# GAT edge scores: the folded matrix of 8 columns as the weights, the turned rows as the stream

## The diff under test

The two operands of the score product change places: the 8 columns of the folded matrix are loaded as weights, and the 128 turned rows are streamed. The product stands in `ps_s` as 8 partitions (heads) by 128 columns (edges). ScalarE copies it to `s_rows` after the copy of the values. One step later TensorE turns it back with a plain fp32 matmul (`s_rows` as the weights, an identity of 8x8 streamed) into `ps_d`, and VectorE adds `part_s` to that. VectorE and TensorE run one step more at the end, and `part_s` has four buffers in place of two.

```diff
-            part_s = f.sb("part_s", [P, 2, H])
+            part_s, s_rows = f.sb("part_s", [P, 4, H]), f.sb("s_rows", [H, 2, P])
+            s_copied, s_turned = f.sem("s_copied"), f.sem("s_turned")
 ...
 # VectorE
-                        nc.vector.tensor_reduce(part_s[:, b, :], v3, X, ALU.add).then_inc(reduced, 1)
-                        dve.wait_ge(reduced, t.m + 1)
-                        dve.wait_ge(s_done, t.m + 1)
-                        nc.vector.tensor_tensor(out, ps_s[:, 0:H], part_s[:, b, :], ALU.add).then_inc(s_read, 1)
-            tiles(dve, ET, 1, step)
+                        nc.vector.tensor_reduce(part_s[:, t.slot(4), :], v3, X, ALU.add).then_inc(reduced, 1)
+                t = t.back(1)
+                if not attention and t.exists(ET):
+                    dve.wait_ge(reduced, t.m + 1)
+                    dve.wait_ge(s_turned, t.m + 1)
+                    nc.vector.tensor_tensor(scores[:, bass.ts(t.m, H)], ps_d[:, 0:H], part_s[:, t.slot(4), :], ALU.add).then_inc(s_read, 1)
+            tiles(dve, ET, 1 if attention else 2, step)
 ...
 # ScalarE
                     nc.scalar.activation(values[:, bass.ts(t.m, D)], ps_v[:], ACT.Copy).then_inc(v_read, 1)
+                    if not attention:
+                        act.wait_ge(s_done, t.m + 1)
+                        if t.reuses(2):
+                            act.wait_ge(s_turned, t.m - 1)
+                        nc.scalar.activation(s_rows[:, b, :], ps_s[0:H, 0:P], ACT.Copy).then_inc(s_copied, 1)
 ...
 # TensorE
                         if t.reuses(1):
-                            pe.wait_ge(s_read, t.m)
+                            pe.wait_ge(s_copied, t.m)
                         for k in range(KC):
                             for j, (xp, wp) in enumerate(((hi, dhi), (hi, dlo), (lo, dhi))):
-                                mm = pe.matmul(ps_s[:, 0:H], xp["k"][:, bass.ts(k, P)], wp[:, bass.ts(k, H)],
+                                mm = pe.matmul(ps_s[0:H, 0:P], wp[:, bass.ts(k, H)], xp["k"][:, bass.ts(k, P)],
                                                start=k == 0 and j == 0, stop=k == KC - 1 and j == 2)
                         mm.then_inc(s_done, 1)
-            tiles(pe, ET, 1, step)
+                t = t.back(1)
+                if not attention and t.exists(ET):
+                    pe.wait_ge(s_copied, t.m + 1)
+                    if t.reuses(1):
+                        pe.wait_ge(s_read, t.m)
+                    pe.matmul(ps_d[:, 0:H], s_rows[:, t.slot(2), :], s.ident[0:H, 0:H], start=True, stop=True).then_inc(s_turned, 1)
+            tiles(pe, ET, 1 if attention else 2, step)
```

## What the kernel has to compute

```python
h = (x @ W.T).reshape(n, 8, 64)
h_src = h[src]
e_src = jnp.einsum('ehd,hd->eh', h_src, a_src)
e_dst = jnp.einsum('ehd,hd->eh', h[dst], a_dst)
e = jax.nn.leaky_relu(e_src + e_dst, 0.2)
# ... gain by edge type and weight, softmax over the edges of a node
msg = h_src * alpha[:, :, None]
```

## The kernel as it stood

| | |
|---|---|
| median of 3 runs | 2662.58 us (2661.98 to 2664.06) |
| profiled execution | 2660.44 us, span 2658.7 us |
| TensorE matmuls (PE), share of span | 83% |
| TensorE weight loads (PEld) | 65% |
| VectorE (DVE) | 62% |
| ScalarE (ACT) | 45% |
| GpSimd (POOL) | 45% |
| mean granted TensorE clock | 0.905 of full |
| score product of the GAT layer | 480 matmuls of 128x8, first at 1569.4 us, last at 1762.4 us |

### One profiled run, no edit

How to read it: one execution, slowest core, us unless ns; L and a number is a source line. 1 busy time by engine, 2 the same in 40 slices (tenths; PEclk the granted TensorE clock), 3 DMA queues, 4 the chain that set the end, 5 groups by cost and what they waited for, 6 DMA issues and landing times. The chain is left out here.

```text
span 2658.7 us, 41768 instructions
## 1 busy us (share of the span) xinstructions
PE 2200.2 (83%) x10740; PEld 1715.2 (65%) x10740; DVE 1660.9 (62%) x4519; ACT 1190.1 (45%) x2587; POOL 1209.5 (45%) x1030
## 2 busy tenths in 40 slices
PE   4469959996999995996999859967567489999675
PEld 3347748885888884774777658855222178888554
DVE  8768859996223224553899835559699833233297
ACT  3123348996222222333899823324477632222155
POOL 3545327764445550003888645400799622112165
PEclk8689979998999997997999979979899889999855
DMA  2153347785555552115799643323799831211144
GB/s 90 7 175 123 107 151 246 244 246 189 175 177 170 175 183 88 64 59 167 213 267 263 184 141 105 107 69 138 253 362 361 312 118 57 62 55 56 64 164 145
DMA packets 212729, 420.76 MB, mean 158 GB/s; under 512 B 47100, under 2 KB 48860, under 8 KB 211872
## 3 DMA queue, kind: packets, MB, share of 16 engines
q1 hardware_dynamic: 156960, 275.05, 30.5%
q0 software_dynamic: 55680, 144.72, 18.9%
HBM read 284.28 MB, written 148.32 MB: 163 GB/s over the span
## 5 line engine op out<-in xcount | busy, mean ns | idle before, releaser
L642 POOL DMA_INDIRECT qkv_xo<-x_d,other_idx x80 | 76.7, 958 | 442.5 <-PE qkv_ps_tk L631 414.8
L1381 DVE TENSOR_TENSOR qkv_prod<-qkv_ps_k,qkv_q 128x512 f32<-128x512 f32 x80 | 55.3, 692 | 314.4 <-PE qkv_ps_k L624 314.4
L1872 POOL DMA_INDIRECT ffn_x<-edge_out_d,place x80 | 125.8, 1573 | 244.8 <-DMA ffn_x<-x_d 231.2
L1421 ACT ACTIVATE values<-qkv_ps_v 128x512 f32 (+1 forms) x80 | 47.8, 597 | 392.6 <-PE qkv_ps_v L624 392.6
L1059 PE MATMUL agg_ps_r<-agg_v,agg_sel 128*128 128x256 f32 x320 | 130.3, 548 | 71.3 <-DVE agg_a L1203 28.8
L642 POOL DMA_INDIRECT res_g<-edge_out_d,place x80 | 111.1, 1388 | 152.8 <-DMA res_shift<-in_gat_b 137.0
L1370 DVE TENSOR_TENSOR qkv_x_o_lo<-qkv_ps_to,qkv_x_o_hi 128x512 fp32r<-128x512 f32 x80 | 55.3, 691 | 178.2 <-ACT qkv_x_o_hi L1409 178.1
L1609 PE MATMUL res_ps_y<-res_x,packed 128*128 128x512 f32 x160 | 92.1, 659 | 81.1 <-DMA res_g<-edge_out_d,place 52.6
L941 ACT ACTIVATE agg_hi<-agg_ps_t 128x512 fp32r<-128x512 f32 x80 | 47.9, 598 | 226.1 <-PE agg_ps_t L631 226.1
L1666 POOL TENSOR_TENSOR sage_y<-sage_x,sage_half 128x512 f32<-128x512 f32 x80 | 103.7, 1296 | 83.6 <-ACT sage_z L696 66.4
L456 POOL DMA_INDIRECT table_d<-pay,slot x80 | 105.3, 1317 | 62.6 <-issue 62.3
(11 more groups left out here) (355 smaller groups left out, 7296.0 us busy)
## 6 DMA issues: line engine op xcount, KB each, us to landing
edge_out_d<-agg_o SPq DMA_DIRECT2D x80, 256.0 KB, 2.0
sage_x<-in_x SPq DMA_DIRECT2D x80, 256.0 KB, 3.2
x_d<-sage_z SPq DMA_DIRECT2D x80, 256.0 KB, 2.7
qkv_nodes<-x_d SPq DMA_DIRECT2D x80, 256.0 KB, 3.0
xb_d<-qkv_nodes SPq DMA_DIRECT2D x80, 256.0 KB, 2.6
ffn_x<-x_d SPq DMA_DIRECT2D x80, 256.0 KB, 4.5
ffn_xb<-xb_d SPq DMA_DIRECT2D x80, 256.0 KB, 3.6
x_d<-ffn_z SPq DMA_DIRECT2D x80, 256.0 KB, 4.2
```

Of the source, the lines that this page charges most:

```text
L642: nc.gpsimd.indirect_dma_start(out=out, out_offset=None, in_=table, in_offset=bass.IndirectOffsetOnAxis(ap=idx[:, t.m:t.m + 1], axis=0)).t ...
L1381: nc.vector.tensor_tensor(prod[:, b, :], ps_k[:], q[:, b, :], ALU.mult).then_inc(k_read, 1)
L1421: nc.scalar.activation(values[:, bass.ts(t.m, D)], ps_v[:], ACT.Copy).then_inc(v_read, 1)
L1872: nc.gpsimd.indirect_dma_start(out=x[:, r, :], out_offset=None, in_=s.edge_out, in_offset=bass.IndirectOffsetOnAxis(ap=order.place[:, t.m: ...
```

## A guess before measuring

TensorE's queue was taken to bound the GAT edge step: 0.48 us saved on the score product less 0.25 for the turn back, net 0.23 a step, 9 us over 40 steps, giving 2653 us, range 2640 to 2684.

## Timing with the edit

New time over old: 0.9983, so close to no change.

The changed kernel takes 2656.85 us (median of 20 runs) against 2661.32 us for the kernel before (20 runs): a ratio of 0.9983, 95% interval 0.9975 to 0.9991, so 4.5 us or 0.17% faster. The forecast was 2653 us.

The account below looks back on a forecast made before the run.

Parts of the forecast that it names:

- TensorE alone sets the step: GAT edge products: TensorE busy 193.65 of 195.00 us, so a step lasts as long as its queue; savings count 40 times.
- The old score product was dear for its 128 loaded columns: Score product: 0.105 us a matmul is the price of loading 128 columns of weights, not of streaming 8.
- The swapped product keeps the rate of the 512-column one: Swapped score product: 128 columns stream in 0.065 us a matmul, twelve in 0.78 for 1.26, 0.48 us less a step.
- The other outcome that was feared: Score product: 128 columns stream like plain fp32, 0.25 us, step 2.0 us longer, kernel 2743 us; slower had chance 0.30.
- The turn back costs 0.25 us: TensorE, each step: the added plain fp32 matmul costs 0.25 us, from FFN records of 0.126 us, two per matmul.
- The tail hides: End of the GAT edge products: the tail after the last tile hides behind VectorE's last product and sum.

## Review

### Why the direction held and three terms of the sum missed

The change makes the kernel 4.5 us faster, 2656.85 against 2661.32 us, half of the 9 us that were predicted. The main cause is a small difference of two larger terms on TensorE's queue, which sets the step of this stage (a step is one tile of 128 edges; there are 40). Loading 8 columns in place of 128 takes 0.59 us off a step, and the turn back, with which TensorE puts the scores back on their edges, gives 0.46 us of it back.

- **TensorE alone sets the step.** The prediction said so from its 193.65 busy us of 195. This held: with the turn back alone left out the step fell from 4.81 to 4.35 us, and the kernel took 2640.41 us, with no wait of TensorE in the loop.
- **The old score product was dear for its 128 loaded columns.** This held. With 128 columns loaded again in the swapped product, 128 streamed as well, a matmul went from 0.06 back to 0.11 us and the kernel to 2682.24 us.
- **The swapped product keeps the rate of the 512-column one.** This held; 0.06 us a matmul, 0.065 predicted. The saving was put at 0.48 us a step and is 0.59, read with the turn back left out: twelve matmuls went from 1.26 to 0.72 us, and the eight transposes behind them from 0.84 to 0.80, for which the sum had nothing; why those are faster stays open. The other outcome that was feared, 128 columns streamed at the rate of plain fp32 (2743 us), did not occur.
- **The turn back costs 0.25 us.** This is the step that failed: the price is 0.46 us. The 0.25 was taken from plain fp32 matmuls of the FFN, which stand in long rows of their kind. Its two records (a plain fp32 matmul leaves two in the trace) do cost that much in a row: a second turn back behind the first added 0.24 us (one run). That the FFN's price fits so well is not shown to have the same reason, as its records load 64 columns and stream 128, and those of the turn back load 128 and stream 8.

  But the turn back uses 8 rows of the array, and stands alone between matmuls of 128. With its weights padded by zeros to 128 rows, it cost 0.21 us, the step fell to 4.56 us and the kernel to 2648.43 us. Putting it behind the 512-column stream left a step of 4.77 us and 2656.95 us; giving it the type F32R of the score product's operands removed one record (0.11 us a step) and left it 0.16 us behind the last score matmul, where score matmuls stand 0.06 apart. So neither its place nor its type is the reason for the extra 0.25 us, and its rows are; the waits ahead of it are not either, as they were the same with 128 rows.

  The Trainium skill, "TensorEngine Tiling (Array Packing)", Key Properties, says that a change of tiling mode drains the engine. The traces fit that: 0.09 us more ahead of the turn back with 8 rows than with 128, and 0.25 us in all. That a matmul of 8 rows counts as another tiling mode, and that the time is a drain, no run shows; the runs show only that the rows decide. Few columns did not cost this: the swapped score matmuls load 8 columns among matmuls of 128, and with the turn back left out the transposes follow the last of them after 0.05 us.
- **The tail hides.** This failed too, by a small amount. From the end of the last value product to the softmax it took 3.40 us before and 4.08 after, 0.68 us more. The accumulator of the turn back has one buffer, and the last turn back waited 1.26 us for VectorE to read it. A second buffer was not tried; with the turn back left out the same stretch took 3.43 us.

The step thus shrinks by 0.13 us and not by the 0.23 us predicted (0.48 - 0.25). That the forecast of 2653 us came within 4 us is in part luck: the saving was put 0.11 us a step too low, which made up for half of the 0.21 us by which the turn back was put too low.

In the two traces the stage is 5.8 us shorter. From the first score matmul of the first tile to that of the last, 39 steps, it is 5.62 us: 0.13 in each of 38, and 0.59 in the first, which has no turn back yet. The tail takes 0.68 us away. The remaining 0.85 us lies ahead of the first score matmul (7.07 to 6.22 us from the first transpose), where no operation was changed: the granted clock was still half (1.2 GHz) from 1566 to 1567 us before, where TensorE had been turning tiles since 1562.35, and full (2.4 GHz) in the same microsecond after, where it had done so since 1563.01, so the first value product took 3.69 us before and 2.85 after. That the change moved this is not shown. Without it the traces differ by 4.9 us in this stage, and the time of all runs moved 4.5 us, with an interval of about 2.4 to 6.7 us, so the two agree.

### What to carry to other kernels

Of two operands of a small product, load the one with few columns: here a matmul with 8 columns loaded and 128 streamed took 0.06 us where the other way round took 0.11. Size what must be added from matmuls in the same surroundings: a matmul of 8 rows, alone among matmuls of 128 rows, cost 0.46 us, about twice what the same two records cost behind another pair (0.24), and padding its weights with zeros to 128 rows made it cheaper (0.21), not dearer. When an addition moves a step later, read the last tile by itself, since a single buffer that never caused a wait inside the loop can cause one there (here 1.26 us).

### What the runs showed of the hardware that was not expected

- A turn back of 8x128 weights cost TensorE 0.46 us; the same with 128x128 weights, 120 rows of them zero, cost 0.21 us. The weights with only 8 columns loaded, in the score product, showed no such price.
- The load shows it too. In the trace of TensorE's weight loads, with 8 rows (the changed kernel):

```profile
1665.73 0.29 PEld L1487 LDWEIGHTS gat_ps_d<-packed,gat_s_rows 8*128 8x128 f32 x2
```

and with 128 rows:

```profile
1661.72 0.30 PEld L1488 LDWEIGHTS gat_ps_d<-packed,gat_s_rows 128*128 128x128 f32 x2
1661.86 0.50 PEld L631 LDWEIGHTS gat_ps_to<-packed,gat_xo 128*128 128x128 f32 x4
```

With 8 rows the load starts together with its own matmul (1665.73), and the load of the transposes behind it with theirs (both 1666.04); with 128 rows it starts together with the matmul before it (1661.72, its own at 1661.78), and the load of the transposes 0.11 us ahead of their first matmul (1661.86 and 1661.97).
